# Edge network of a four-layer graph kernel: ScalarE's order within a turn, and one signal for each half of the normalised rows

## The chip, the cores and the metric

The kernel runs on one core of a Trainium2 chip. The metric is the device time of one execution in microseconds. All engines of the core work from their own instruction streams and meet through semaphores: TensorE (PE), VectorE (DVE), ScalarE (ACT), GpSimd (POOL) and SyncE (SP).

## What is computed

Four graph layers, each with layer norm and ReLU ahead and a residual sum behind, on 100,000 nodes of 128 features and 50,000 edges that are sorted by `dst`. The change lies in the first layer, the edge network, where the target of the sum is the node `src`:

```python
edge_index = jnp.stack([src, dst])
h = jnp.maximum(_layernorm(x, axis=-1), 0.0)
msg = jnp.concatenate([h[row], h[col], edge_attr], axis=-1)
hid = jax.nn.relu(msg @ W1 + b1)
msg_out = hid @ W2 + b2
x = x + jax.ops.segment_sum(msg_out, row, num_segments=x.shape[0])
```

Here `row` is `src` and `col` is `dst`; W1 is 320 x 256, W2 is 256 x 128. The three other layers follow in passes of their own over windows of nodes.

## The kernel before

The edge network works on 98 turns of 512 edges. Every engine runs its own `near_step` for each turn, software-pipelined: in turn i the step `one` is edge block i-1, `t2` is block i-2, and so on to `t5`. For a block of 512 edges the work goes as follows.

- GpSimd gathers the 512 rows of `x` at `src` (four indirect DMAs of 128 rows, line 741, `rows`). It does so up to four blocks ahead. In the same step it adds the finished sums of the block eight turns before into `x1` by four indirect DMAs (line 751, reading the ring buffers `nt` and `no`). These go in two pairs; each pair waits until the pair before has landed, since two edges may add to the same node. The order of a step is: two gathers, two scatters, two gathers, two scatters.
- SyncE loads 384 consecutive node rows for each 128 edges around their `dst` (line 566, `na` or `nb`, the near nodes), the edges' places in them (line 563, `ntmp`), the edge attributes (line 557, `eav`) and the block's `src` values as a row (line 543, `idx_row`). The near nodes of a block are loaded once the expansion of two blocks before has been done.
- VectorE makes one-hot matrices from `ntmp` (line 1066), and TensorE expands the target rows from the near nodes with them (line 1764) into PSUM bank 7, which the program calls `bank_pair`, as it does bank 6. There is one bank 7, so an expansion waits until ScalarE has read the one before.
- VectorE takes mean and variance of the gathered source rows (line 1051) and of bank 7 (lines 1054 and 1061); ScalarE takes the root (line 1447); VectorE makes `rstd` and `nmr` (lines 973 and 975, signal `norm_ready`); ScalarE normalises the eight 128x128 tiles into `xn` (line 1508), four of source rows and four of target rows, and signals `xn_ready`. There is one `xn`.
- TensorE turns the eight tiles (line 1700) and the attributes (line 1781); ScalarE copies them out with ReLU as `hTs`, `hTd` and `eT` (line 1499); TensorE multiplies by W1 (lines 1771 to 1773), ScalarE adds bias and ReLU (`ehid`, line 1494), TensorE multiplies by W2 into bank 5 (lines 1798 and 1802).
- ScalarE copies the messages' high part (line 1488, `halves`), VectorE subtracts it for the low part (line 1045), and TensorE sums messages of equal `src` in bank 6 (line 1791) with the equality matrices of VectorE (line 1073). ScalarE copies the sums into a ring of eight buffers (line 1503, `nt` and `no`), from which GpSimd scatters them.

Of a turn each engine does parts for different blocks, in a fixed order that is written out in its `near_step`. ScalarE's order is: high part of t4's messages, root for `one`, two activations of t3, three copies of t2, copy of t5's sums, normalisation of `one`. TensorE's is: expansion of `one`, first product of t3, turning of t2, sums of t5, second product of t3. The signals that the change touches: `mlp.xn_ready` goes up by one per block, after the last of the eight tiles. GpSimd waits for it before it gathers into a row buffer again (three blocks back), TensorE before an expansion (the block before, because of bank 7) and before turning a block.

When the last turn is through, GpSimd still has the scatters of eight turns to do; the next pass starts with gathers from the finished `x1` (line 772).

Of the kernel before, what the change touches and what calls it, by code (L numbers as in the profile page):

```python
# [9 lines left out]
ACT = mybir.ActivationFunctionType  # L10
# [80 lines left out]
def wait_past(eng, sem, value):  # L91

    if not isinstance(value, int) or value > 0:
        eng.wait_ge(sem, value)
# [19 lines left out]
def build(nc, x, src, dst, ea, ew, m1_w1, m1_b1, m1_w2, m1_b2, l1_w, l1_b, g_w1, g_b1, g_w2, g_b2, l3_w, l3_b, out):  # L114
# [11 lines left out]
    with ctx:  # L126
# [11 lines left out]
        t2 = dram("t2", [NR, D])  # L138
# [80 lines left out]
        xn = sb("xn", [128, 8, 128])  # L219
# [15 lines left out]
        rstd = sb("rstd", [128, 2, 8])  # L235
        nmr = sb("nmr", [128, 2, 8])
# [25 lines left out]
        bank = [ctx.enter_context(nc.psum_tensor(f"bank{i}", [128, 512], F32)) for i in range(6)]  # L262
# [87 lines left out]
        mlp, wag, gc1, gc2, gra = Edge("mlp", lead=True), Edge("wag", lead=True), Edge("gc1", norm=False), Edge("gc2", norm=False), Edge("gra")  # L350
# [125 lines left out]
        def rows4(t):  # L476

            return rows[:, :, :, :].rearrange("p u (v s) f -> p (u v) s f", s=4)[:, t.slot(4), :, :]
# [192 lines left out]
        def _(pool):  # L671
# [22 lines left out]
            def gate(*waits):  # L694

                for s, v in waits:
                    wait_past(pool, s, v)
                pool.sem_inc(gates, 1)
# [34 lines left out]
            def near_step(at):  # L733

                new, old = at(0), at(RING)
                if new:
                    gate((mlp.gidx_ready, new.n + 1), (mlp.xn_ready, new.n - 3))
                for b in range(2):
                    if new:
                        for s in (2 * b, 2 * b + 1):  # L740
                            pool.indirect_dma_start(rows4(new)[:, s, :], None, x, bass.IndirectOffsetOnAxis(ap=gidx4(new)[:, s:s + 1], axis=0))\  # L741
                                .then_inc(mlp.loaded[new.slot(4)], 16)
                    if old:
                        if b == 0:
                            gate((mlp.out_ready, old.n + 1), (mlp.sidx_ready, old.n + 1))
                            if old.first():
                                gate((x1_set, 112))

                        gate((mlp.scattered, 64 * old.n + 32 * b))
                        for s in (2 * b, 2 * b + 1):  # L750
                            pool.indirect_dma_start(x1, bass.IndirectOffsetOnAxis(ap=sidx8[:, old.slot(RING), s:s + 1], axis=0),  # L751
                                                    ring_rows(old)[:, 128 * s:128 * s + 128], None, compute_op=ALU.add).then_inc(mlp.scattered, 16)
                if new and new.i is None and 2 <= new.n < 8:
                    gather_window_blocks((new.n - 2) // 3, (new.n - 2) % 3)
# [681 lines left out]
        def _(act):  # L1436
# [46 lines left out]
            def near_step(at):  # L1483
                one, t2, t3, t4, t5 = at(1), at(2), at(3), at(4), at(5)
                if t4:
                    act.wait_ge(msg_psum, t4.n + 1)
                    wait_past(act, mlp.summed, t4.n - 1)
                    S.activation(high[:, t4.slot(), :, :].bitcast(F32R), by4(bank[5][:, :]), ACT.Copy).then_inc(msg_high, 1)  # L1488
                if one:
                    root(mlp, one, 8)  # L1490
                if t3:
                    for c in range(2):
                        act.wait_ge(hid_psum, 2 * t3.n + c + 1)
                        S.activation(ehid[:, c, :], bank[3 + c][:, :], ACT.Relu, bias=b1c[:, c:c + 1]).then_inc(hid_out, 1)
                if t2:
                    for j, (to, of, func) in enumerate(((hTs, bank[0], ACT.Relu), (hTd, bank[1], ACT.Relu), (eT, bank[2], ACT.Copy))):
                        act.wait_ge(turned, 3 * t2.n + j + 1)
                        p = 64 if j == 2 else 128
                        S.activation(to[:, :], of[0:p, :], func).then_inc(turned_out, 1)
                if t5:  # L1500
                    act.wait_ge(mlp.summed, t5.n + 1)
                    wait_past(act, mlp.scattered, 64 * (t5.n - RING + 1))
                    S.activation(ring_rows(t5), bank[6], ACT.Copy).then_inc(mlp.out_ready, 1)
                if one:
                    act.wait_ge(mlp.norm_ready, one.n + 1)
                    for s in range(8):
                        of = rows4(one)[:, s, :] if s < 4 else bank[7][:, 128 * (s - 4):128 * (s - 4) + 128]
                        ins = S.activation(xn[:, s, :], of, ACT.Identity, bias=nmr[:, one.slot(), s:s + 1], scale=rstd[:, one.slot(), s:s + 1])
                    ins.then_inc(mlp.xn_ready, 1)

            edge_network(act, lambda: run(act, Part(EDGE_TURNS, 5, near_step), oldest=RING + 1, unroll=RING), lambda: run(act, Part(EDGE_TURNS, 4, mlp_step)))

# [144 lines left out]
        def _(pe):  # L1657
# [97 lines left out]
            def near_step(at):  # L1755
                one, t2, t3, t5 = at(1), at(2), at(3), at(5)
                if one:
                    pe.wait_ge(met_ready, one.n + 1)
                    pe.wait_ge(near_in[one.slot()], 80 * (one.use() + 1))
                    wait_past(pe, mlp.xn_ready, one.n)  # L1760
                    for s in range(4):
                        f = slice(128 * s, 128 * s + 128)
                        for j in range(CHUNKS):
                            ins = T.matmul(bank[7][:, f], met[j][:, f], near_nodes[one.slot()][:, s, j, :], start=(j == 0), stop=(j == CHUNKS - 1))
                    ins.then_inc(expanded, 1)
                if t3:
                    pe.wait_ge(turned_out, 3 * t3.n + 3)
                    wait_past(pe, hid_out, 2 * t3.n)
                    for c in range(2):
                        f = slice(128 * c, 128 * c + 128)  # L1770
                        T.matmul(bank[3 + c][:, :], w1s[:, f], hTs[:, :], start=True, stop=False)
                        T.matmul(bank[3 + c][:, :], w1d[:, f], hTd[:, :], start=False, stop=False)
                        T.matmul(bank[3 + c][:, :], w1e[:, f], eT[:, :], start=False, stop=True).then_inc(hid_psum, 1)
                if t2:
                    pe.wait_ge(ea_loaded[t2.slot()], 16 * (t2.use() + (2 if last_turn(t2) else 1)))
                    pe.wait_ge(mlp.xn_ready, t2.n + 1)
                    wait_past(pe, turned_out, 3 * t2.n)
                    turn_rows(bank[0], lambda s: xn[:, s, :]).then_inc(turned, 1)
                    turn_rows(bank[1], lambda s: xn[:, 4 + s, :]).then_inc(turned, 1)
                    for s in range(4):  # L1780
                        ins = T.transpose(bank[2][0:64, 128 * s:128 * s + 128], eav[:, t2.slot(), s, :], ident[:, :])
                    ins.then_inc(turned, 1)
                if t5:
                    pe.wait_ge(msg_split, t5.n + 1)
                    pe.wait_ge(mlp.eq_ready, t5.n + 1)
                    wait_past(pe, mlp.out_ready, t5.n)
                    for s in range(4):
                        first = 2 * (s // 2)
                        for r in (first, first + 1):
                            for part in (low, high):  # L1790
                                ins = T.matmul(bank[6][:, 128 * s:128 * s + 128], pair_eq(t5, r)[:, 128 * (s % 2):128 * (s % 2) + 128].bitcast(F32R),
                                               part[:, t5.slot(), r, :].bitcast(F32R), start=(r == first and part is low), stop=(r > first and part is high))
                    ins.then_inc(mlp.summed, 1)
                if t3:
                    pe.wait_ge(hid_out, 2 * t3.n + 2)
                    wait_past(pe, msg_split, t3.n)
                    bias4 = bias_split[:, 2, :].bitcast(F32R).rearrange("p (a f) -> p a f", a=1).to_broadcast([128, 4, 128])
                    T.matmul(bank[5][:, :], ones[:, :].bitcast(F32R), bias4, start=True, stop=False)
                    for s in range(4):
                        f = slice(128 * s, 128 * s + 128)  # L1800
                        for c in range(2):
                            ins = T.matmul(bank[5][:, f], ehid[:, c, f], w2c[:, c, :], start=False, stop=(s == 3 and c == 1))
                    ins.then_inc(msg_psum, 1)
# [229 lines left out]
```

## Time and profile before

| | |
|---|---|
| median of 3 runs | 6039.45 us (6037.83 to 6042.67) |
| profiled execution | 6046.21 us |
| its span, first to last instruction | 6044.5 us |
| TensorE, VectorE, ScalarE, GpSimd busy | 83%, 65%, 46%, 56% of the span |
| DMA | 970.66 MB, mean 161 GB/s |
| edge network, from its first gathers to the next pass | about 174 to 1777 us |

The profile is that of one execution. A row of the timeline gives start, length, engine, line, operation, out<-in, how many instructions were merged, and in brackets how long the engine was idle before it and what ended that. A row of waits gives the engine and line that waited, for what, the total in us, how many times, and the longest. A queue's own issues stand under SPq. The idle time of an engine that nobody waits for costs nothing.

### The profile page before, as it was taken

The numbers are of one execution on the slowest core, as the hardware profiler recorded it, in microseconds if no ns is written. First come the engines' busy times: TensorE is split into PE (matmuls) and PEld (weight loads), VectorE is DVE, ScalarE is ACT, GpSimd is POOL, SyncE is SP. The second block draws the span as 40 slices with busy tenths as digits, with TensorE's granted clock in tenths as the row PEclk, the third lists the DMA queues.
The fourth block names the chain that finished last, engine by engine and source line by source line (L and its number), as shares of the span: only waits on it lengthen the run. The fifth ranks groups of instructions, "written<-read, shape, count | busy, mean of one in ns | idle before, by whom it ended". The sixth has DMA issues, their size and how long they took to land.

```text
span 6044.5 us, 119360 instructions
## 1 busy us (share of the span) xinstructions
PE 5009.7 (83%) x30754; PEld 3930.5 (65%) x30754; DVE 3909.3 (65%) x15299; ACT 2774.7 (46%) x7059; POOL 3390.9 (56%) x3207
## 2 busy tenths in 40 slices
PE   0588988988968888888999999999987777666666
PEld 0466666666647676776777777777776677555555
DVE  1344554554549999996555555555557778788887
ACT  0344444444439999995111111111123333388887
POOL 0666666666655555554333333333347777677776
PEclk9999999999979999999999999999999999899999
DMA  9555555555536666565333334444447777666666
GB/s 328 157 124 129 126 125 127 128 125 126 128 57 193 192 191 194 190 194 165 117 117 117 117 118 117 119 118 119 118 134 246 242 243 250 209 187 185 187 187 175
DMA packets 608213, 970.66 MB, mean 161 GB/s; under 512 B 157339, under 2 KB 260885, under 8 KB 607295
## 3 DMA queue, kind: packets, MB, share of 16 engines
q1 hardware_dynamic: 461156, 711.08, 37.5%
q0 software_dynamic: 145792, 206.63, 16.5%
q10 hardware_dynamic: 1147, 51.78, 2.5%
q14 instruction: 94, 0.77, 0.0%
q8 instruction: 24, 0.39, 0.0%
HBM read 683.58 MB, written 336.72 MB: 169 GB/s over the span
## 4 chain that ended last, share of the span: by engine, by line
PE 33%; issue 17%; DMA 16%; DVE 14%; POOL 13%; SPq 3%; ACT 2%; DVEq 1%; POOLq 0%; ACTq 0%
PE bank L1862 12%; PE bank L1867 11%; POOL rows L772 8%; DMA x<-no,sidx 5%; DMA x<-nt,sidx 5%; POOL x L751 4%; PE bank_pair L1952 3%; DMA rows<-z,wgidx 3%; DVE nstats L963 2%; SPq L516 2%; DMA rows<-x,wgidx 2%; DVE stats L963 2%; DVE eq L1290 2%; DVE nt L1321 2%; PE bank_pair L1933 2%
## 5 line engine op out<-in xcount | busy, mean ns | idle before, releaser
L772 POOL DMA_INDIRECT rows<-x,wgidx x1176 | 1131.8, 962 | 636.0 <-ACT xn L1453 305.4
L772 POOL DMA_INDIRECT rows<-h,wgidx x588 | 554.7, 943 | 1078.7 <-DVE wgidx L1277 917.4
L1560 ACT ACTIVATE nhid<-bank,gb 128x512 f32<-128x512 f32 x392 | 269.4, 687 | 1382.1 <-PE bank L1867 1382.1
L1290 DVE TENSOR_SCALAR eq<-node_no,win_key 128x352 fp32r<-128x352 f32 (+2 forms) x2352 | 763.1, 381 | 18.9 <-PE bank_pair L1933 15.8
L1933 PE MATMUL bank_pair<-rows,eq 128*128 128x128 f32 x4704 | 590.9, 285 | 206.6 <-DMA rows<-z,wgidx 127.7
L772 POOL DMA_INDIRECT rows<-z,wgidx x588 | 605.7, 1030 | 239.2 <-issue 165.8
L1862 PE MATMUL bank<-gw,nhid 128*128 128x128 f32 x6272 | 736.2, 276 | 1.8 <-issue 1.8
L1862 PEld LDWEIGHTS bank<-gw,nhid 128*128 128x128 f32 x6272 | 716.0, 192 | 3.4 <-issue 3.4
L1933 PEld LDWEIGHTS bank_pair<-rows,eq 128*128 128x128 f32 x4704 | 562.2, 199 | 235.2 <-issue 235.2
L1867 PE MATMUL bank<-nT,gw 128*128 128x512 f32 x1568 | 706.8, 593 | 0.0
L741 POOL DMA_INDIRECT rows<-in_x_dram,gidx x392 | 409.1, 1044 | 279.9 <-DVE gidx L1038 160.7
L1908 PE MATMUL bank<-eq,xw 128*128 128x512 f32 (+2 forms) x1176 | 410.7, 486 | 151.5 <-DVE eq L1290 151.4
L1234 DVE TENSOR_SCALAR nhid<-bank,gb 128x512 f32<-128x512 f32 x392 | 294.4, 751 | 361.5 <-PE bank L1867 340.5
L1618 ACT ACTIVATE nT<-ntmp,dinv_x 128x128 f32<-128x128 f32 x784 | 250.4, 390 | 556.2 <-DVE no L1387 529.8
L1986 PE MATMUL bank<-eq,halves 128*128 128x512 f32 (+2 forms) x1176 | 261.2, 360 | 282.7 <-DVE halves L1407 282.6
L1045 DVE TENSOR_TENSOR halves<-bank,halves 128x512 fp32r<-128x512 f32 x98 | 67.8, 692 | 628.0 <-ACT halves L1488 628.0
L1867 PEld LDWEIGHTS bank<-nT,gw 128*128 128x128 f32 x1568 | 283.6, 191 | 282.0 <-issue 282.0
L1447 ACT ACTIVATE sd<-mv,eps_c 128x3 f32<-128x3 f32 (+1 forms) x490 | 145.7, 297 | 664.0 <-DVE mv L1061 466.0
L751 POOL DMA_INDIRECT x<-nt,sidx x200 | 321.1, 1605 | 195.5 <-DMA x<-nt,sidx 147.2
L1986 PEld LDWEIGHTS bank<-eq,halves 128*128 128x128 f32 x1176 | 207.5, 199 | 338.2 <-DVE halves L1407 229.8
L1908 PEld LDWEIGHTS bank<-eq,xw 128*128 128x128 f32 x1176 | 212.6, 194 | 328.2 <-issue 151.1
L751 POOL DMA_INDIRECT x<-no,sidx x192 | 309.1, 1610 | 184.7 <-DMA x<-no,sidx 137.8
(205 smaller groups left out, 10689.8 us busy)
## 6 DMA issues: line engine op xcount, KB each, us to landing
na<-x SPq DMA_DIRECT2D x392, 256.0 KB, 3.0
x<-nt SPq DMA_DIRECT2D x196, 256.0 KB
h<-no SPq DMA_DIRECT2D x196, 256.0 KB
na<-h SPq DMA_DIRECT2D x196, 256.0 KB, 3.8
nb<-dinv_rows SPq DMA_DIRECT2D x196, 256.0 KB, 4.3
z<-no SPq DMA_DIRECT2D x196, 256.0 KB
na<-z SPq DMA_DIRECT2D x196, 256.0 KB, 2.9
nb<-x SPq DMA_DIRECT2D x196, 256.0 KB, 3.6
```

Of the source, the lines that this page charges most:

```text
L741: pool.indirect_dma_start(rows4(new)[:, s, :], None, x, bass.IndirectOffsetOnAxis(ap=gidx4(new)[:, s:s + 1], axis=0))\
L751: pool.indirect_dma_start(x1, bass.IndirectOffsetOnAxis(ap=sidx8[:, old.slot(RING), s:s + 1], axis=0), ring_rows(old)[:, 128 * s:128 * s + ...
L772: pool.indirect_dma_start(rows4(t)[:, s, :], None, of, bass.IndirectOffsetOnAxis(ap=wgidx[:, t.slot(4), s:s + 1], axis=0))\
L1234: V.tensor_scalar(nhid[:, c, :], bank[1 + c][:, :], gb1[:, c:c + 1], 0.0, ALU.add, ALU.max)\
L1290: ins = V.tensor_scalar(reached(eq[:, t.slot(), s, :], s).bitcast(F32R), reached(node_no[:, :], s), win(win_key, t)[:, s:s + 1], None, ALU ...
L1560: S.activation(nhid[:, c, :], bank[1 + c][:, :], ACT.Relu, bias=gb1[:, c:c + 1]).then_inc(ghid_act, 1)
L1618: ins = S.activation(nT[:, t.slot(), f], ntmp[:, t.slot(), f], ACT.Copy, scale=dinv_x3[:, t.slot(4), k:k + 1])
L1862: ins = T.matmul(bank[5][:, f], nhid[:, c, f], gw2[:, c, :], start=(c == 0), stop=(c == 3))
L1867: T.matmul(bank[1 + c][:, :], gw1[:, 128 * c:128 * c + 128], of, start=True, stop=True).then_inc(ghid_psum, 1)
L1908: ins = T.matmul(part_of(bank[t.slot()][:, :]), of[:, s, :], part_of(eq[:, t.slot(), s, :]), start=(s == 1), stop=(s == 2))
L1933: ins = T.matmul(to[:, f], eq[:, t.slot(), s, f], rows4(t)[:, s, :], start=(s == 0), stop=(s == TILES - 1))
L1986: ins = T.matmul(part_of(bank[t.slot()][:, :]), part[:, t.slot(), s, :].bitcast(F32R), part_of(eq[:, t.slot(), s, :]).bitcast(F32R), start ...
```

## The change

ScalarE's `near_step` does the normalisation before the copy of the sums, the four target tiles (bank 7, tiles 4 to 7 of `xn`) ahead of the four source tiles, and signals `xn_ready` after each four: two per block. The three waits for it count accordingly. TensorE's expansion waits only for the first signal of the block before, that of bank 7; turning waits for both; GpSimd's wait means both signals of the same block as before.

```diff
@@ GpSimd, near_step
-                    gate((mlp.gidx_ready, new.n + 1), (mlp.xn_ready, new.n - 3))
+                    gate((mlp.gidx_ready, new.n + 1), (mlp.xn_ready, 2 * new.n - 6))
@@ ScalarE, near_step
+                if one:
+                    act.wait_ge(mlp.norm_ready, one.n + 1)
+                    for first, of in ((4, bank[7]), (0, rows4(one).rearrange("p s f -> p (s f)"))):
+                        for s in range(4):
+                            k = first + s
+                            ins = S.activation(xn[:, k, :], of[:, 128 * s:128 * s + 128], ACT.Identity, bias=nmr[:, one.slot(), k:k + 1], scale=rstd[:, one.slot(), k:k + 1])
+                        ins.then_inc(mlp.xn_ready, 1)
                 if t5:
                     act.wait_ge(mlp.summed, t5.n + 1)
                     wait_past(act, mlp.scattered, 64 * (t5.n - RING + 1))
                     S.activation(ring_rows(t5), bank[6], ACT.Copy).then_inc(mlp.out_ready, 1)
-                if one:
-                    act.wait_ge(mlp.norm_ready, one.n + 1)
-                    for s in range(8):
-                        of = rows4(one)[:, s, :] if s < 4 else bank[7][:, 128 * (s - 4):128 * (s - 4) + 128]
-                        ins = S.activation(xn[:, s, :], of, ACT.Identity, bias=nmr[:, one.slot(), s:s + 1], scale=rstd[:, one.slot(), s:s + 1])
-                    ins.then_inc(mlp.xn_ready, 1)
@@ TensorE, near_step
-                    wait_past(pe, mlp.xn_ready, one.n)
+                    wait_past(pe, mlp.xn_ready, 2 * one.n - 1)
...
-                    pe.wait_ge(mlp.xn_ready, t2.n + 1)
+                    pe.wait_ge(mlp.xn_ready, 2 * t2.n + 2)
```

ScalarE in a full turn of the edge network before, from the last of the three copies of t2 to the first activation of the next turn; `bank_pair` is bank 6 in the copy to `nt` and bank 7 in the normalisation:

```order
L1499 ACTIVATE eT<-bank 64x512 [waits mlp_turned]
L1503 ACTIVATE nt<-bank_pair 128x512 [waits mlp_summed]
L1508 ACTIVATE xn<-rows,nmr,rstd 128x128 [waits mlp_norm_ready]
L1508 ACTIVATE xn<-rows,nmr,rstd 128x128 x3
L1508 ACTIVATE xn<-bank_pair,nmr,rstd 128x128 x4
L1488 ACTIVATE halves<-bank 128x4x128 [waits mlp_summed,mlp_messages]
L1447 ACTIVATE sd<-mv,eps_c 128x8 [waits mlp_var_ready]
```

The copy with its wait for the sums stands ahead of the eight tiles, of which those of bank 7 are the last.

The same place of ScalarE's turn with the change:

```order
L1499 ACTIVATE eT<-bank 64x512 [waits mlp_turned]
L1505 ACTIVATE xn<-bank_pair,nmr,rstd 128x128 [waits mlp_norm_ready]
L1505 ACTIVATE xn<-bank_pair,nmr,rstd 128x128 x3
L1505 ACTIVATE xn<-rows,nmr,rstd 128x128 x4
L1510 ACTIVATE nt<-bank_pair 128x512 [waits mlp_summed]
L1488 ACTIVATE halves<-bank 128x4x128 [waits mlp_summed,mlp_messages]
L1447 ACTIVATE sd<-mv,eps_c 128x8 [waits mlp_var_ready]
```

The tiles of bank 7 now follow the copy of `eT` directly, and the copy to `nt` has moved behind all eight. The order on the other engines is the same as before, but for register instructions that work out the doubled counts on TensorE and GpSimd.

## Rows read from the trace of the kernel before

**Rows 1.** Windows view: stretch, its us, busy us (instructions) of PE, PEld, DVE, ACT, POOL, PEclk, DMA share, GB/s.
```profile
400.00:1600.00 1200.00, 1072.75 (x6237) 748.85 (x6237) 604.25 (x3003) 548.36 (x1231) 820.12 (x617) 1.00 0.57 126
```

**Rows 2.** Waits from 400 to 1600 us: total, times, longest.
```profile
PE bank_pair L1764 <- ACT xn L1508: 127.9, 77, 1.7
DVE stats L1054 <- PE bank_pair L1764: 82.9, 77, 1.1
...
POOL x L751 <- DMA x<-nt,sidx: 114.2, 58, 2.9
POOL x L751 <- DMA x<-no,sidx: 102.9, 50, 2.9
POOL rows L741 <- issue: 92.1, 302, 0.3
```

**Rows 3.** Chain of waits, 400 to 1660 us, shares by line.
```profile
by line: issue 24.7%; DMA x<-nt,sidx 22.5%; DMA x<-no,sidx 21.5%; POOL x L751 15.6%; POOL rows L741 6.4%; ACT xn L1508 1.6%; PE bank_pair L1764 1.6%; PE bank L1773 1.2%; PE bank L1771 1.1%; PE bank_pair L1791 1.0%; PE bank L1772 1.0%; PE ba
```

**Rows 4.** Timeline of one turn, all engines.
```profile
1000.83 0.17 DVE L975 SCALAR_TENSOR_TENSOR nmr<-mv,rstd 128x8 f32<-128x8 f32 x1
...
1003.76 0.58 ACT L1499 ACTIVATE eT<-bank 64x512 f32<-64x512 f32 x1
...
1005.48 0.60 ACT L1503 ACTIVATE nt<-bank_pair 128x512 f32<-128x512 f32 x1 [1.14 <-PE bank_pair L1791]
1005.48 1.95 PE L1802 MATMUL bank<-w2c,ehid 128*128 128x128 f32 x16
1005.97 1.64 ACT L1508 ACTIVATE xn<-rows,nmr,rstd 128x128 f32<-128x128 f32 x4
...
1007.51 1.48 ACT L1508 ACTIVATE xn<-bank_pair,nmr,rstd 128x128 f32<-128x128 f32 x4
...
1008.88 0.60 ACT L1488 ACTIVATE halves<-bank 128x512 fp32r<-128x512 f32 x1
...
1009.05 0.71 PE L1764 MATMUL bank_pair<-nb,xw 128*128 128x128 f32 x4 [1.62 <-ACT xn L1508]
...
1009.51 0.69 DVE L1045 TENSOR_TENSOR halves<-bank,halves 128x512 fp32r<-128x512 f32 x1 [6.38 <-ACT halves L1488]
...
1017.66 1.09 PE L1700 MATMUL bank<-ident,xn 128*128 128x128 f32 x8
```

**Rows 5.** The same timeline: two of SyncE's issues.
```profile
1004.44 0.33 SPq L543 DMA_DIRECT2D idx_row<-src_pad  x1
...
1012.70 1.91 SPq L566 DMA_DIRECT2D nb<-in_x_dram  x4
```

**Rows 6.** The same timeline: GpSimd's scatters of one turn and the next.
```profile
1009.47 1.62 POOL L751 DMA_INDIRECT x<-no,sidx  x1 [0.82 <-DMA x<-no,sidx]
...
1011.39 1.59 POOL L751 DMA_INDIRECT x<-no,sidx  x1 [0.30 <-issue]
...
1018.54 1.62 POOL L751 DMA_INDIRECT x<-no,sidx  x1 [2.77 <-DMA x<-no,sidx]
...
1020.46 1.60 POOL L751 DMA_INDIRECT x<-no,sidx  x1 [0.30 <-issue]
...
1025.15 1.62 POOL L751 DMA_INDIRECT x<-nt,sidx  x1 [0.49 <-issue]
```

**Rows 7.** Timeline of GpSimd: its first scatter, and a gap a turn later.
```profile
278.70 1.64 POOL L751 DMA_INDIRECT x<-nt,sidx  x1 [0.30 <-issue]
...
289.94 1.59 POOL L751 DMA_INDIRECT x<-nt,sidx  x1 [0.30 <-issue]
...
294.43 1.61 POOL L751 DMA_INDIRECT x<-nt,sidx  x1 [0.31 <-issue]
```

**Rows 8.** Timeline of GpSimd: its 90th round of scatters; the next pass's first gather.
```profile
1664.61 1.61 POOL L751 DMA_INDIRECT x<-nt,sidx  x1 [0.40 <-issue]
...
1777.42 1.01 POOL L772 DMA_INDIRECT rows<-x,wgidx  x1 [2.92 <-DVE wgidx L1277]
```

## The prediction

> **What bounds the kernel now.** I read the windows view first, then the waits, the chain, and at last the timeline of one turn. The change touches only the edge network, which takes the stretch from about 190 to 1776 us, so only that stretch is read.
>
> A turn of 512 edges takes 15.6 us there: 1200 us hold 77 turns, by the count of TensorE's wait [rows 1, 2]. TensorE is busy 1072.75 of the 1200 us, 13.93 us a turn, at the full clock of 2.4 GHz (granted 1.00) [rows 1]. Its only wait is one a turn, 127.9 us over 77, or 1.66 us: the expansion of target rows (L1764) waits for ScalarE's `xn` [rows 2]. 13.93 and 1.66 make the whole turn, so the loop through this wait sets the pace of TensorE, ScalarE and VectorE.
>
> The timeline shows why ScalarE is late [rows 4]. It ends the copy of `eT` at 1003.76 + 0.58 = 1004.34, and the scale and bias that it needs for the next work have lain there since 1001.00. But next in its order stands the copy of the summed messages, which waits for TensorE's sums and starts at 1005.48, after 1.14 us idle. Only then come the eight normalisations, the source rows ahead of the target rows. The target rows lie in PSUM bank 7, which the next expansion overwrites, so TensorE, free at 1005.48 + 1.95 = 1007.43, may begin only at 1009.05.
>
> GpSimd is the second thing to look at, because the stage ends with it. In the chain of waits the two ring buffers' scatter DMAs and GpSimd's scatters and gathers carry most [rows 3]. GpSimd waits for no other engine: before gathers it idles 0.3 us of plain issue, and the rest is its own scatters' landing, 114.2 + 102.9 us, 2.8 us a turn [rows 2]. It trails the compute engines without being held by them, and yet keeps their pace. I read this as a lock through the DMA engines: SyncE issues the next near nodes right behind an expansion (1012.70), and the `idx_row` load at 1004.44 [rows 5]. GpSimd's turn is two scatter pairs of 3.5 us and two gaps with two gathers each. The pair that ends at 1012.98, just as the near nodes are on their way, leaves a gap of 5.56 us; the other, ending at 1022.06, one of 3.09 us [rows 6]. The smallest gap, which two gathers fill by themselves, is 2.90 us, from 291.53 to 294.43 [rows 7]. So GpSimd alone could turn in 2 x (3.51 + 2.90) = 12.8 us. If it runs early it meets more of the near load and is slowed; if late, less.
>
> **The change, part by part.**
>
> *ScalarE's order.* The normalisations move ahead of the copy and of that copy's two waits. The four from bank 7 come first: from about 1004.3 to 1005.8, by their 1.48 us. Their signal is then there 1.6 us before TensorE is free, so L1764 waits for nothing. The source rows follow until about 1007.4 (1.64 us); TensorE reads `xn` only 8.6 us after the expansion's start (1017.66) [rows 4]. Saved: 1.66 us a turn; I keep 0.07 for the hand-over, since L1764 started 0.06 after the last normalisation. New turn: 14.0 us.
>
> *The copy, two us later.* Its sums are long ready, so it costs its 0.60 us and no wait. Its readers are TensorE's next sums, most of a turn on, and scatters eight turns behind: nothing.
>
> *What queues behind it.* The copy of the messages' high part (L1488) can start at about 1007.9 instead of 1008.88, but against the expansion, which moves from 1009.05 to 1007.5, that is 0.5 us later. VectorE's subtraction (1009.51) follows it. Cover: VectorE then waits 82.9 us over 77 turns, 1.08 us a turn, for the expansion [rows 2], so the 0.5 us vanishes there. Without that cover it would be 0.5 us a turn, 45 us in all.
>
> *The second signal, and the doubled counts* on TensorE and GpSimd: no wait is added, at most a register instruction a turn, which no row shows; the nearest row is GpSimd's idle 0.3 us before an issue [rows 2], so at most 0.3 us on GpSimd, which has 14.0 - 12.8 = 1.2 us a turn to spare. GpSimd's count still means all eight tiles of an earlier turn, on which it does not wait today. Nothing.
>
> *GpSimd and the queues.* This is the uncertain term, bounded by rows. To turn in 14.0 us its gaps must fall from 5.56 + 3.09 = 8.65 to 7.0, between the 5.80 that two gathers twice take and today's sum. As compute gets ahead, each turn GpSimd slips 1.6 us later against the near load. A pair that starts later against a load that ends at the same place waits less, so I expect the slip to stop after some 3 us, or up to half a turn (7 us) if the other pair becomes the one that meets the load. This is paid once. If the gaps do not shrink, nothing is gained at all: that is the other bound.
>
> **Sum.** GpSimd's scatter of the first turn is at 278.70, behind gathers that wait for no one, and stays there; the 90th is at 1664.61, 89 turns or 15.57 us each on [rows 7, 8]. 89 x (15.57 - 14.0) = 140 us, one more turn's 1.6, less 3 for the slip: 139 us. The last eight scatter rounds, up to the next stage's first gather at 1777.42 [rows 8], have no gathers and no near loads beside them and stay as they are. Later stages only move forward. The profiled execution took 6046.2 us, 6.8 above the median: 5907 there, **5900 us** as a median. Every turn at 13.93 and no slip gives 89 x 1.64 + 2 = 148, so 5891; the first turns may add some 7 us.
>
> **The rivals.** No change is anything within 12 us (0.2%).
>
> *GpSimd takes over at an in-between pace.* Compute gets ahead until its own need of gathered rows holds it, and the turn settles between 14.0 and 15.57, say 14.8: 89 x 0.77 = 69 us, 5970. For it: the gaps over 5 us and the chain; against: the floor of 12.8.
>
> *Nothing moves.* GpSimd's 15.57 was its own all along and only by chance TensorE's: 6039. Against it: two independent paces would have drifted, and one engine would wait for the other somewhere in 1200 us; neither does [rows 2].
>
> *Slower.* Both pairs meet loads. The shorter turn brings `idx_row` and the next near nodes closer: 1004.44 to 1012.70 is 8.26 us, less 1.6 is 6.6, while a pair with its smallest gap takes 6.4. If no quiet space is left, one gap stays at 5.56 and the other grows halfway from 3.09 towards it, 4.3: 7.03 + 5.56 + 4.3 = 16.9 us a turn, 89 x 1.3 = 118 us more, 6157. It decides once the gaps together pass 8.65. The Trainium skill, DMA: Bandwidth & Descriptors, Issuing engines are not separate DMA queues, says that transfers started by different engines run on the same 16 DMA engines and interleave; by that rule this rival is alive, for the same bytes now fall into less time. The trace agrees that the loads slow the scatters: 5.56 against 2.90 us. Against the rival: the DMA engines are 57% busy [rows 1]; 15.58 / 14.0 makes it 63%.
>
> **How the numbers follow.** Forecast 0.66, its own range 5882 to 5915; in-between pace 0.17, anywhere from 5915 to 6025; nothing 0.08; slower 0.09. The range 5882 to 5985 takes the forecast and over half of the in-between case, about 0.77, with the bound of 0.5 us for a lost cover inside it. Faster: 0.66 + 0.17 less the edge of the latter, 0.82; same 0.09; slower 0.09.
>
> **What would show it.** Right: L1764 no longer waits for `xn`; TensorE's busy share in the same stretch goes from 89% to over 98%; ScalarE's copy follows the normalisations without idling; GpSimd's gaps sum to about 7.0 us; the next stage's first gather comes near 1638 instead of 1777.42, and what follows keeps its length. Wrong: VectorE's statistics of gathered rows, or GpSimd's gate, show up as waits of a us or more a turn, or GpSimd's gaps stay at 8.65.

## The result and the profile after

| | before | after |
|---|---|---|
| median of 4 runs each, us | 6038.64 (6035.03 to 6042.67) | **5874.65** (5870.91 to 5882.9) |
| ratio, with its 95% interval | 1 | 0.9728 (0.9716 to 0.974) |
| profiled execution, span, us | 6044.5 | 5869.4 |

The change takes 164 us off by the medians and 175.1 by the two profiled spans. The forecast was 5900, a saving of 139 us, and its range went from 5882 to 5985: the direction, the place and the mechanism were right, the size was too small by 25 us, and the median lies 7 us under the range.

The windows view of the kernel after, with the columns of [rows 1]:

```profile
400.00:1400.00 1000.00, 1000.00 (x5929) 705.94 (x5926) 601.23 (x2850) 513.33 (x1172) 775.08 (x585) 1.00 0.65 144
```

TensorE is busy for the whole of 1000 us; [rows 1] had 1072.75 of 1200. Its waits for ScalarE are gone from the waits view of the same stretch:

```profile
DVE halves L1045 <- ACT halves L1488: 348.1, 73, 5.2
...
DVE stats L1054 <- PE bank_pair L1765: 30.3, 73, 0.4
POOL x L751 <- DMA x<-nt,sidx: 29.8, 28, 1.5
POOL x L751 <- DMA x<-no,sidx: 25.2, 24, 1.7
```

No line of TensorE's matmuls stands among them, and of its weight loads (PEld) only plain issue. VectorE's wait for the expansion, the cover of the prediction, fell from 1.08 us a turn [rows 2] to 30.3 / 73 = 0.42. GpSimd's waits for its own scatters fell to 55.0 over 73 turns, 0.75 us a turn, from 2.8. The chain of waits from 400 to 1500 us, which was GpSimd's and its transfers' [rows 3], is now all TensorE's:

```profile
by line: PE bank_pair L1765 19.6%; PE bank L1774 15.3%; PE bank L1772 13.9%; PE bank L1803 13.1%; PE bank_pair L1792 12.8%; PE bank L1773 12.5%; PE bank L1701 7.5%; PE bank L1782 3.2%; PE bank L1799 2.1%
```

The timeline of one turn answers to [rows 4, 5, 6] (start, us, engine and line; in brackets the idle time before, and what ended it):

```profile
993.84 1.01 POOL L741 DMA_INDIRECT rows<-in_x_dram,gidx  x1 [0.30 <-issue]
...
995.16 0.97 POOL L741 DMA_INDIRECT rows<-in_x_dram,gidx  x1 [0.30 <-issue]
...
1002.62 0.58 ACT L1499 ACTIVATE eT<-bank 64x512 f32<-64x512 f32 x1
...
1003.09 1.49 ACT L1505 ACTIVATE xn<-bank_pair,nmr,rstd 128x128 f32<-128x128 f32 x4
...
1004.34 1.95 PE L1803 MATMUL bank<-w2c,ehid 128*128 128x128 f32 x16
1004.46 1.66 ACT L1505 ACTIVATE xn<-rows,nmr,rstd 128x128 f32<-128x128 f32 x4
1005.57 1.59 POOL L751 DMA_INDIRECT x<-no,sidx  x1 [0.30 <-issue]
1006.00 0.60 ACT L1510 ACTIVATE no<-bank_pair 128x512 f32<-128x512 f32 x1
...
1006.12 0.61 PE L1765 MATMUL bank_pair<-na,xw 128*128 128x128 f32 x4
...
1007.72 0.86 DVE L1051 BATCH_NORM_STATS2 stats<-rows 128x6 f32<-128x128 f32 x4
...
1009.68 1.88 SPq L566 DMA_DIRECT2D na<-in_x_dram  x4
...
1010.06 1.62 POOL L751 DMA_INDIRECT x<-no,sidx  x1 [0.30 <-issue]
...
1011.98 1.76 POOL L751 DMA_INDIRECT x<-no,sidx  x1 [0.30 <-issue]
```

ScalarE normalises the target rows straight behind the copy of `eT`. They are done at 1004.58, 1.54 us before the expansion (L1765), which follows the second product (L1803) without a break; the copy of the summed messages no longer idles. GpSimd's gap from 1007.16 to 1010.06 is now 2.90 us, the time that two gathers fill by themselves [rows 7].

Where the 175.1 us went, by the profiles:

| stretch | before, us | after, us | gain |
|---|---|---|---|
| up to GpSimd's first scatter | 278.70 | 279.05 | -0.3 |
| 89 turns to its 90th round of scatters | 1385.91 | 1217.62 | 168.3 |
| from there to the next pass's first gather | 112.8 | 109.3 | 3.5 |
| the rest | 4267.1 | 4263.4 | 3.6 |

The last row, 3.6 us, is not an effect of the change: over the thirteen profiled kernels of this document the stages behind the edge network took from 4252.5 to 4268.9 us. The two points after, in GpSimd's timeline, answer to [rows 8]:

```profile
1496.67 1.61 POOL L751 DMA_INDIRECT x<-nt,sidx  x1 [1.24 <-DMA x<-nt,sidx]
...
1605.96 1.01 POOL L772 DMA_INDIRECT rows<-x,wgidx  x1 [2.85 <-DVE wgidx L1277]
```

So a turn took 13.68 us (1217.62 / 89) instead of 15.57, where the forecast had 14.0.

### The profile page after: what moved, and what is told of

Its sections match the earlier page's. It is cut to its first block, busy times and chain, and to the rows that moved or that the text cites. A ratio compares the mean times of both kernels' runs of the same rounds, so it can differ in the third digit from the quotient of the medians.

```text
span 5869.4 us, 119386 instructions
## 1 busy us (share of the span) xinstructions
PE 4985.1 (85%) x30754; PEld 3923.1 (67%) x30754; DVE 3932.0 (67%) x15299; ACT 2762.6 (47%) x7059; POOL 3390.4 (58%) x3207
## 4 chain that ended last, share of the span: by engine, by line
PE 54%; DVE 15%; issue 12%; POOL 8%; DMA 6%; SPq 3%; ACT 2%; DVEq 1%; POOLq 0%; ACTq 0%
PE bank L1863 12%; PE bank L1868 12%; POOL rows L772 8%; PE bank_pair L1765 5%; PE bank L1774 3%; PE bank L1772 3%; PE bank_pair L1953 3%; DMA rows<-z,wgidx 3%; PE bank L1803 3%; PE bank L1773 3%; PE bank_pair L1792 3%; SPq L516 2%; DVE nstats L963 2%; DVE nt L1321 2%; DVE stats L963 2%
## 5 line engine op out<-in xcount | busy, mean ns | idle before, releaser
L741 POOL DMA_INDIRECT rows<-in_x_dram,gidx x392 | 396.7, 1012 | 279.4 <-DVE gidx L1038 160.3
```

## The experiments

All ratios are to the kernel before. "Turn" is the time from one expansion to the next, a mean over the steady loop; where single turns differ it is given to a tenth, since its second digit depends on the stretch taken. The **head start** is the time from the end of a block's fourth gather on GpSimd to VectorE's statistics on its rows; gathers and statistics are paired by counting both from the first turn, turn 0. In the timeline above that is 1007.72 - (995.16 + 0.97) = 11.6 us. In the kernel before it is 1010.12 - (983.15 + 1.20) = 25.8 us:

```profile
983.15 1.20 POOL L741 DMA_INDIRECT rows<-in_x_dram,gidx  x1 [0.30 <-issue]
...
1010.12 0.86 DVE L1051 BATCH_NORM_STATS2 stats<-rows 128x6 f32<-128x128 f32 x4
```

### Each half of the change alone

**Order only**: before, with the copy of the sums behind the normalisation; source rows still first, one signal.

```diff
-                if t5:
-                    act.wait_ge(mlp.summed, t5.n + 1)
-                    wait_past(act, mlp.scattered, 64 * (t5.n - RING + 1))
-                    S.activation(ring_rows(t5), bank[6], ACT.Copy).then_inc(mlp.out_ready, 1)
                 if one:
                     act.wait_ge(mlp.norm_ready, one.n + 1)
...
                     ins.then_inc(mlp.xn_ready, 1)
+                if t5:
+                    act.wait_ge(mlp.summed, t5.n + 1)
+                    wait_past(act, mlp.scattered, 64 * (t5.n - RING + 1))
+                    S.activation(ring_rows(t5), bank[6], ACT.Copy).then_inc(mlp.out_ready, 1)
```

> The kernel before with ScalarE's copy of the sums moved behind the normalisations; source rows still go first and one signal tells of all eight tiles. Theory (the turn is TensorE's unbroken stream of 13.68 us, and the order freed it): the eight tiles end about when TensorE comes free, so the expansion waits 0.0 to 0.2 us and TensorE loses the 0.27 us that it gains when it does not run dry: a turn of 13.7 to 14.0 us, 5875 to 5900 us. Rival (the early signal of bank 7 is what frees TensorE): the gain is small, a turn over 14.8 us, over 5970 us.

Measured: 5888.0 us, 0.9749 (0.9732 to 0.9765). The windows view and the timeline:

```profile
400.00:1400.00 1000.00, 1000.00 (x5837) 700.76 (x5835) 588.03 (x2822) 505.19 (x1153) 772.10 (x578) 1.00 0.64 142
```

```profile
1005.00 1.49 ACT L1504 ACTIVATE xn<-bank_pair,nmr,rstd 128x128 f32<-128x128 f32 x4
...
1006.53 0.71 PE L1764 MATMUL bank_pair<-nb,xw 128*128 128x128 f32 x4
```

The eighth normalisation ends 0.04 us before the expansion starts. The waits view shows no wait of TensorE for ScalarE, and TensorE is busy throughout, but the turn is 13.87, and the first four matmuls of the expansion take 0.71 us, not 0.61: a hand-over just in time still costs 0.19 us a turn, which a busy share of 100% hides.

**Signal only**: after, with the copy of the sums put back ahead of the normalisation; target rows first, two signals.

```diff
+                if t5:
+                    act.wait_ge(mlp.summed, t5.n + 1)
...
                 if one:
                     act.wait_ge(mlp.norm_ready, one.n + 1)
                     for first, of in ((4, bank[7]), (0, rows4(one).rearrange("p s f -> p (s f)"))):
...
                         ins.then_inc(mlp.xn_ready, 1)
-                if t5:
-                    act.wait_ge(mlp.summed, t5.n + 1)
...
```

> The changed kernel with ScalarE's copy put back ahead of the normalisations; the target rows still go first and signal by themselves. Theory: the four target tiles end 2.0 us after the copy's start, about 0.3 us behind the time at which TensorE comes free: a turn of 13.95 to 14.2 us, 5895 to 5925 us, so that either half alone brings most of the gain. Rival (the order is what frees TensorE): a turn over 14.8 us, over 5970 us.

Measured: 5904.53 us, 0.9783 (0.9767 to 0.9799), turn 14.05. Of the wait of 1.66 us a turn 20.4 / 71 = 0.29 is left, on the load of the weights (PEld). From the waits and the timeline:

```profile
PEld bank_pair L1765 <- ACT xn L1509: 20.4, 71, 0.3
```

```profile
1009.97 0.60 ACT L1503 ACTIVATE no<-bank_pair 128x512 f32<-128x512 f32 x1 [1.14 <-PE bank_pair L1792]
...
1010.46 1.50 ACT L1509 ACTIVATE xn<-bank_pair,nmr,rstd 128x128 f32<-128x128 f32 x4
```

Either half takes most of the wait away: 147 us from the order alone, 130 from the signal alone (the kernel before had a median of 6034.95 beside these two), 164 from both. They are two ways to the same 1.66 us and don't add up.

### Who sets the pace

**Before with small loads**: in the loop a third of the near nodes is loaded, 128 rows instead of 384 for each 128 edges; the rest of the buffer keeps old rows. **After with small loads**: the same in the kernel after.

```diff
+                    if t.i is None:
                         sp.dma_start(near_nodes[t.slot()][:, s, :, :].rearrange("p j f -> p (j f)"),
...
+                    else:
+                        sp.dma_start(near_nodes[t.slot()][:, s, 0, :], x[bass.ds(firsts[s], 128), :]).then_inc(near_in[t.slot()], 16)
```

> The kernel before, with only a third of the near nodes loaded in the turns of the loop (128 rows instead of 384 for each 128 edges; the other two chunks keep old rows, so that the expanded target rows are not those of the reference). Theory (TensorE's wait for ScalarE sets the turn, GpSimd is only held to it by the near load's traffic): the turn stays at 15.5 to 15.6 us; GpSimd catches up until its signals from the compute engines hold it, so the edge network ends some 13 us earlier: 6020 to 6030 us, with GpSimd's waits now on VectorE or ScalarE. Rival (GpSimd's and the DMA's pace sets the turn): the turn falls below 15 us and the time below 5990 us. Rival (GpSimd's 15.57 us is its own): its gaps stay at 8.6 us in all, the time at 6039 us.

Measured: 6033.4 us, 1.0001 (0.9992 to 1.0011), turn 15.59. In the waits view TensorE's wait stays (as two rows now, of matmuls and of weight loads), and GpSimd, which before waited for no engine, stands at its gate:

```profile
PE bank_pair L1767 <- ACT xn L1511: 106.0, 64, 1.7
POOL rows L744 <- ACT xn L1511: 68.6, 24, 2.9
PEld bank_pair L1767 <- ACT xn L1511: 57.7, 32, 1.8
```

The turn is as expected, the time, 6020 to 6030, is not: the next pass starts 9.7 us earlier in the profiled run (1767.74), and the median is the same as before. With the loads small, GpSimd's head start grows from 27.5 us in turn 12 to 38.1 by turn 33, where the gate stops it. So in the kernel before GpSimd had no pace of its own to enforce: "nothing moves" had no ground, and the full loads had held GpSimd in step.

> The changed kernel with a third of the near nodes loaded in the turns of the loop (target rows not those of the reference). Theory (TensorE's stream sets the turn): the turn stays at 13.68 us; GpSimd, now nearly free of gaps, runs up to its gates, so that the next pass starts 10 to 22 us earlier: 5850 to 5868 us. Rival (the DMA traffic sets the turn of the changed kernel): a turn below 13.4 us and a time below 5840 us.

Measured: 5863.43 us, 0.9712 (0.9698 to 0.9726), turn 13.69, as with full loads:

```profile
400.00:1400.00 1000.00, 1000.00 (x5923) 705.46 (x5923) 596.82 (x2847) 512.24 (x1172) 775.36 (x586) 1.00 0.52 106
```

The loads cost the kernel after nothing per turn. The time came out as expected, but not for the reason given: of the 11 us the profiles show 3.0 before the next pass's first gather (1602.91), where 10 to 22 were expected, and the rest behind it, in stages that differ as much between unchanged kernels.

**Light TensorE**: after, with 16 matmuls a turn left out. **Light, small loads**: the same with a third of the near loads.

```diff
-                            for part in (low, high):
...
+                            ins = T.matmul(bank[6][:, 128 * s:128 * s + 128], pair_eq(t5, r)[:, 128 * (s % 2):128 * (s % 2) + 128].bitcast(F32R),
+                                           high[:, t5.slot(), r, :].bitcast(F32R), start=(r == first), stop=(r > first))
...
-                        for c in range(2):
-                            ins = T.matmul(bank[5][:, f], ehid[:, c, f], w2c[:, c, :], start=False, stop=(s == 3 and c == 1))
+                        ins = T.matmul(bank[5][:, f], ehid[:, 0, f], w2c[:, 0, :], start=False, stop=(s == 3))
```

> The changed kernel with 16 of TensorE's matmuls a turn left out: the sums take only the high part of the messages (8 matmuls less), and the second product only one of its two halves (8 less); the messages are not those of the reference. It asks for the next bound. TensorE alone would need 13.68 - 1.8 = 11.9 us a turn. Theory: GpSimd becomes the bound, with 12.8 us as its floor and one pair of scatters still beside the near load: 12.8 to 13.4 us a turn, a gain of 25 to 80 us, 5795 to 5850 us, with VectorE waiting for gathered rows. Rival (GpSimd has room): 11.9 us a turn, about 5715 us. Rival (GpSimd is at its limit already): 5870 us.

Measured: 5910.74 us, 0.9794 (0.9774 to 0.9814): with less work on TensorE 36 us **slower** than the kernel after. The windows and the waits say why:

```profile
400.00:1400.00 1000.00, 917.60 (x4615) 613.39 (x4614) 559.13 (x2769) 488.67 (x1136) 751.27 (x569) 0.94 0.62 140
```

```profile
DVE stats L1051 <- DMA rows<-in_x_dram,gidx: 166.9, 59, 7.2
```

VectorE waits for gathered rows, up to 7.2 us at a time, a line that the kernel after does not have. The head start is used up (1.5 to 5.3 us from turn 9 on), single turns last from 12.29 to 18.1 us, the mean is 14.1, and the granted clock is 0.94. The clock alone is not the reason: TensorE is busy 917.6 us for 71 turns, 12.9 us a turn, so it waits for over a microsecond of each. None of the three expectations came true.

> The kernel with the lighter TensorE (16 matmuls a turn left out, as above) and, beside that, a third of the near nodes loaded in the turns of the loop; target rows and messages are not those of the reference. Theory (with the lighter TensorE GpSimd is the bound, and what keeps it from its floor of 12.8 us is the traffic of the near load): the turn falls from 14.1 to 12.8 to 13.2 us, the time from 5911 to 5790 to 5830 us. Rival (VectorE's and ScalarE's own chain holds the lighter turn): it stays at 14 us, 5900 us or more.

Measured: 5871.62 us, 0.972 (0.9706 to 0.9735), turn 13.7, and VectorE still waits for rows:

```profile
DVE stats L1054 <- DMA rows<-in_x_dram,gidx: 202.2, 71, 5.5
```

Both expectations missed. The near loads explain some 0.4 us of such a turn, the step from 14.1; but a loop in which GpSimd's rows come late still turns in 13.7 on average with small loads, not in 12.8. At 13.68 the kernel after has little to gain from a faster TensorE alone.

### Two steady paces

**Seven behind, six behind**: after, with the scatters 7 or 6 turns behind the gathers instead of 8. That shortens the last rounds, and GpSimd starts with less of a head start.

```diff
-                new, old = at(0), at(RING)
+                new, old = at(0), at(7)
...
-            edge_network(pool, lambda: run(pool, Part(EDGE_TURNS, RING, near_step), unroll=RING), lambda: run(pool, Part(EDGE_TURNS, lag, step)))
+            edge_network(pool, lambda: run(pool, Part(EDGE_TURNS, 7, near_step), unroll=RING), lambda: run(pool, Part(EDGE_TURNS, lag, step)))
```

> The changed kernel with GpSimd's scatters seven turns behind its gathers instead of eight, nothing else. After the last gather it then has seven rounds of scatters alone instead of eight, at 12.0 us each. Theory: the sums that it needs are copied out before it comes to them, so the turn stays at 13.68 us and one round goes: 12 us less, 5860 to 5866 us. Rival (the copy is not there yet and GpSimd waits in each turn, so that its pairs meet the loads otherwise): no gain, 5875 us or more.

Measured: 5895.33 us, 0.9781 (0.9743 to 0.982), but the median hides two groups: 5864.68, 5868.2, 5869.13 and 5921.53, 5929.85, 5938.66. The profiled run is of the first group: turn 13.68, and the next pass's first gather comes at 1599.94, 6.0 us earlier than in the kernel after. Its head start was down to 3.3 us in turn 8 and then 4.9 on average. The slower group was not profiled.

> The same with six turns behind. Theory: the copy of the sums comes about 3 us after GpSimd would take them, so it settles up to 6 us later against the near load and two rounds go: 18 to 24 us less, 5850 to 5857 us. Rival: GpSimd waits for the copy in each turn and VectorE for its rows, a turn over 13.9 us, 5870 us or more.

Measured: 5939.78 us, 0.9839 (0.9826 to 0.9852), turn 14.4, gaps of 2.9 and 4.4 us. The rival's time came, but not its reason: in the loop VectorE waits for rows, GpSimd never for the copy. The head start is 1.7 us in turn 8. The waits, and VectorE's timeline over three turns:

```profile
DVE stats L1051 <- DMA rows<-in_x_dram,gidx: 247.2, 64, 7.4
```

```profile
988.14 0.87 DVE L1051 BATCH_NORM_STATS2 stats<-rows 128x6 f32<-128x128 f32 x4 [1.55 <-DMA rows<-in_x_dram,gidx]
...
1004.97 0.87 DVE L1051 BATCH_NORM_STATS2 stats<-rows 128x6 f32<-128x128 f32 x4 [6.08 <-DMA rows<-in_x_dram,gidx]
...
1017.25 0.86 DVE L1051 BATCH_NORM_STATS2 stats<-rows 128x6 f32<-128x128 f32 x4
```

A turn of 16.83 us is followed by one of 12.28. The theory formed here: the loop has two steady paces. Where GpSimd keeps a head start, TensorE sets 13.68; where it has lost it, VectorE waits for rows and the two together set about 14.4, in the range that the prediction gave to its in-between pace. Which one holds depends on the start alone. The rival: the loss comes from the shorter distance itself, in every turn.

**Late start**: after, 8 behind as it was, with 16 more small gathers on GpSimd in its steps 6 and 7, once, before the first scatter.

```diff
+                if new and new.i is None and 6 <= new.n < 8:
+                    for k in range(8):
+                        to = (dout, mout)[new.n - 6][0:HALF, k // 4, k % 4, 0:3 * BLOCK]
+                        pool.indirect_dma_start(to, None, blocks[:, :, :].rearrange("a j b -> a (j b)"),
+                                                bass.IndirectOffsetOnAxis(ap=window_block[:, 0, k:k + 1], axis=0)).then_inc(blocks_in, 16)
...
```

> The changed kernel with eight more small gathers on GpSimd in its steps 6 and 7 each, into buffers that nobody reads: 16 x 1.25 = 20 us, once, at the start of the edge network. In the changed kernel GpSimd's rows lie ready 11.5 us before VectorE reads them, so this takes more than that head start. Theory (two steady states: GpSimd ahead and TensorE's stream unbroken, or VectorE waiting for rows and GpSimd's own pace): it falls into the second and stays there, a turn of 14.0 to 14.5 us, 5910 to 5950 us, with VectorE's wait for rows in every turn. Rival (the delay is paid once): VectorE waits some 10 us at the start, then 13.68 us a turn: 5875 to 5895 us.

Measured: 5952.82 us, 0.9857 (0.9841 to 0.9872), turn 14.4, 3 us above the expected range; its loop is that of the kernel after. The first scatter comes at 297.26, 18.2 us late, and the time grows by 78. The head start is 1.6 us in turn 8 and never over 4.6 behind it. The waits read as in the kernel six behind:

```profile
DVE stats L1056 <- DMA rows<-in_x_dram,gidx: 250.1, 64, 7.4
```

```profile
297.26 1.64 POOL L751 DMA_INDIRECT x<-nt,sidx  x1 [0.30 <-issue]
```

**Seven or six behind, late blocks**: 16 of the 48 gathers of window blocks, which GpSimd makes in its first steps, are moved to its last rounds of scatters, where it otherwise waits. That gives back a head start at the beginning.

```diff
...
+                        tail = old.n - (EDGE_TURNS - 7) if old.i is None and not new else 4
+                        if 0 <= tail < 4:
+                            gather_window_blocks(32 + 4 * tail + 2 * b, 2)
-                if new and new.i is None and 2 <= new.n < 8:
-                    gather_window_blocks((new.n - 2) // 3, (new.n - 2) % 3)
+                if new and new.i is None and 2 <= new.n < 6:
+                    gather_window_blocks(8 * (new.n - 2), 8)
...
```

> The changed kernel with the scatters seven turns behind the gathers, and GpSimd's start made lighter: 16 of the 48 gathers of window blocks move from its steps 6 and 7 to its last rounds of scatters, where it idles 2.5 us between pairs. Theory (the runs over 5920 us of the kernel with seven turns had lost GpSimd's head start at the beginning, which was 4.8 us in the profiled one): now all runs agree within 20 us, 5860 to 5870 us, a turn of 13.68 us. Rival (seven turns behind are too near for another reason): runs over 5910 us again.

Measured: 5857.38 us, 0.97 (0.9687 to 0.9714); all five runs lie between 5847.32 and 5864.25, within 17 us, where 5860 to 5870 was expected.

> The same with six turns behind. Theory: GpSimd keeps its head start, the turn stays at 13.68 us, and two rounds less come at the end: 5848 to 5862 us, under the changed kernel in all runs. Rival (the copy of the sums of six turns ago comes too late for GpSimd): it waits for ScalarE in each turn or VectorE for rows, 14 us a turn or more, 5900 us or more.

Measured: 5854.13 us, 0.9693 (0.968 to 0.9707), between 5848.91 and 5861.01. Both turn in 13.68, and both beat the kernel after, by 17 and 20 us; the two can't be told apart. So the distance is not what costs: six behind is slow with those 16 gathers in its first steps, and as fast as any without them. The timelines, last gather of a turn and the statistics on it, of seven behind and then of six behind:

```profile
986.07 0.97 POOL L742 DMA_INDIRECT rows<-in_x_dram,gidx  x1 [0.30 <-issue]
...
1005.62 0.86 DVE L1055 BATCH_NORM_STATS2 stats<-rows 128x6 f32<-128x128 f32 x4
```

```profile
1001.44 0.97 POOL L742 DMA_INDIRECT rows<-in_x_dram,gidx  x1 [0.30 <-issue]
...
1007.15 0.86 DVE L1055 BATCH_NORM_STATS2 stats<-rows 128x6 f32<-128x128 f32 x4
```

The head starts are 1005.62 - 987.04 = 18.6 and 1007.15 - 1002.41 = 4.7 us; the kernel after had 11.6. They lie 7.0 and 6.9 us apart, half a turn of 13.68 each, and GpSimd's gaps sum to 6.5 us in all three: GpSimd sits in one of several places half a turn apart.

## Why the prediction was right in its mechanism and too small in its size

**TensorE's wait**: right. L1764 waited because the copy stood ahead of the normalisation and the source rows ahead of the target rows. Both halves, tried alone, took the wait away or nearly.

**New turn, 14.0 us**: the step that failed, by 0.32 us a turn, 28 us over 89 turns. The range ended too high for the same reason: it took 13.93 for the shortest turn and came to 5891, less some 7 us for the first turns, of which nothing showed (GpSimd's first scatter came 0.3 us later, not earlier). The miss of 0.32 had three parts. The 0.07 us kept for a hand-over wasn't needed: the target rows are done 1.54 us early. The other 0.25 is the busy time of 13.93, which the prediction took for a floor. It isn't one, since the shown spans of matmuls overlap. In [rows 4] the second product ends at 1005.48 + 1.95 = 1007.43, and the wait is counted from there; after, it ends at 1006.29, and the expansion starts at 1006.12, 0.17 before that. And the first four matmuls after the wait took 0.71 us [rows 4], in the unbroken stream 0.61. So the removal of a wait listed at 1.62 gave 1.62 + 0.17 + 0.10 = 1.89 us, which is the whole of 15.57 - 13.68 (by the means from expansion to expansion, a wait of 1.66 gives 1.93 of 15.60 - 13.68 = 1.92). The Trainium skill, Perfetto Trace Analysis, Identifying the Most-Contended Engine, says that matmul busy time doesn't tell how near TensorE is to its limit, since matmuls are pipelined, and points to the share of peak arithmetic and to the busy share of the weight loads instead. The traces agree: the order-only kernel and the kernel after are both 100% busy, with turns of 13.87 and 13.68; the weight loads' share tells them apart in the right direction, 700.76 and 705.94 of 1000 us, though by 0.7% where the turns differ by 1.4%.

**GpSimd and its slip, 3 us**: the direction was right, the term wasn't needed. GpSimd's 89 turns average the 13.68 of TensorE, so no net slip is in them. It gave up head start instead, from some 25 us to 11.6, most of it before its first scatter, while the gathers of window blocks run (16.8 in turn 7, where the kernel before has 27.9; 11.2 and 23.8 in turn 8). It took a new place against the near loads: the gap within a round of scatters is the short one now, 2.90 on average instead of 5.27, and the one between two rounds averages 3.64 instead of 3.27. The sum of 6.54 was forecast as 7.0; it was 8.54 before, by the same count. That the loads hold GpSimd in step is supported by the places half a turn apart, and by the kernel before, where GpSimd ran off when the loads were cut; in the kernel after with small loads the head start averages 13.7 us, between two of those places. How a load pushes a scatter was not measured by itself.

**The floor of 12.8 us**: too low, though the sum doesn't contain it. It added two shortest gaps; no run's steady mean came near it, and the light kernel with small loads gave 13.7.

**The copy later, L1488, the second signal at no cost**: right. VectorE's wait for the expansion fell by 0.66 us a turn and still covers L1488; no wait of GpSimd's gate appeared.

**The end and the later stages**: right in kind; 3.5 us gained up to the next pass's first gather against 1.6 forecast, which was not looked into; the 3.6 in the rest are within what those stages vary by.

**The rivals**: "nothing moves" and "slower" did not come; the slower one needed a gap sum over 8.65, and it fell. The in-between pace did not come either, but it is real: 14.1 to 14.4 us in the light, six-behind and late-start kernels. The kernel after is there with a start 18 us later. The prediction's argument against it, the floor of 12.8, was wrong; what keeps it away is the head start, to which the prediction gave no number. That 11.6 us of it were left was luck.

What stays open: why GpSimd and VectorE, once they wait for each other, settle at about 14.4 us, when GpSimd keeps 13.68 with the same loads beside it.

## What to carry to other kernels

A wait on TensorE can cost more than its line in the waits view: the restart behind it and the hidden overlap of the matmuls come with it, here 1.89 us for a wait of 1.62. Don't take TensorE's busy time for a floor.

Give an early consumer its own signal, and put work that waits behind work that is ready; try each alone, since two such edits may buy the same wait.

Where a gathering engine runs ahead of those that use its rows, measure by how much. Work that is taken from its start can be worth more than the same work's duration: 18 us more at the start cost 78, and moving 16 small gathers to the end made a shorter distance usable.

## What was not expected of the hardware

- Less work on TensorE made the kernel slower (5910.74 against 5874.65 us): the faster consumer used up GpSimd's head start, and VectorE then waited for rows.
- The same program, seven behind, ran in two groups some 60 us apart (about 5867 and 5930 us). The late-start and late-block kernels, and a head start of only 3.3 us in the profiled run, suggest that the start decides; a run of the slower group was not profiled, so that is argued and not shown.
- A matmul of the expansion shows 0.28 us, yet the next starts 0.11 us behind it: four in 0.61 us.
